# Half of each first score stack issued from ScalarE's queue, with reordered slots and a reordered end

## What was changed

In layer one, jobs 4 to 31, the three transfers of the upper half of the partitions of the first stack leave SP's list and are issued in ACT's list, at the end of slot 5, after the high parts of q and k (`qk_higher`) and a wait for the low ones. The second stack of job 2 gets the same. In slot 0 of the long steps the value projection and its copy stand ahead of the turned maxima. In slot 6 DVE makes the low part of hidden pair 1 after the product of gate and up of pair 2. Where layer two's weights are split, the steps stand in later slots. In the opening some steps change places. At the end DVE takes several copies over from ACT and the last sum from POOL; that sum and its store are made in two halves.

```diff
--- before.py
+++ after.py
@@ -36,7 +36,7 @@
 OPENED = 3
 SHARED = 3
-UPPER_BY_ACT = ((0, 0), (0, 1), (1, 0), (2, 0))
+UPPER_BY_ACT = ((0, 0), (0, 1), (1, 0), (2, 0), (2, 1))
 LAST_ITERATION = JOBS + 3
@@ -505,10 +505,10 @@
                     weigh(i, sl)
                     if sl == 0:
+                        if on(i):
+                            project_v(i)
                         if on(i - 1):
                             max_turn(i - 1, 1)
-                        if on(i):
-                            project_v(i)
                         if on(i - 4, 0):
@@ -577,9 +577,10 @@
                         max_turn(2, 0)
                         project_out(0)
+                    if sl == 6:
+                        turnA(4)
                     if sl == 7:
                         turnB(0)
-                        turnA(4)
@@ -830,6 +831,33 @@
                                        op0=ALU.mult, op1=ALU.mult).then_inc(n.o_normed, 1)
+            def last_take_o(g):
+                wait(dve, n.pv_made, JOBS - 1, 4, g + 1)
+                if g == 0:
+                    wait(dve, n.o_turned, JOBS - 2, 2, 2)
+                V.tensor_copy(oT[:, g, :], o_bank[:, 0:S]).then_inc(n.o_taken, 1)
+
+            def last_attn_high():
+                j = JOBS - 2
+                o = bank(j, "oT")
+                wait(dve, n.a_turned, j, 1, 1)
+                wait(dve, n.out_made, j - 1, 1, 1)
+                V.tensor_copy(ath[:, :, :], o[:, :].rearrange("p (t n) -> p t n", t=KT)).then_inc(n.a_high, 1)
+
+            def last_scale_row():
+                j = JOBS - 4
+                wait(dve, n.scaledB, j, 2, 2)
+                wait(dve, n.rstdB, j, 1, 1)
+                for tt in range(TT):
+                    V.tensor_scalar(x_ffn[:, tt, :], x_ffn[:, tt, :], rstd[1][:, tt:tt + 1], None, ALU.mult)\
+                     .then_inc(n.scaled_row, 1)
+
+            def last_finish(tt):
+                j = JOBS - 1
+                wait(dve, n.scaled_row, j - B, 2, tt + 1)
+                wait(dve, n.shifted, j - B, 1, 1)
+                V.tensor_tensor(out_of(j)[:, tt, :], out_of(j)[:, tt, :], x_ffn[:, tt, :], ALU.add).then_inc(n.finished, 1)
+
             def attn_low(j):
@@ -916,9 +944,9 @@
                     maxima(1, sl)
                     if sl == 0:
+                        low_half(1, 0)
+                    if sl == 1:
                         times_cos(2, 0)
-                    if sl == 1:
-                        low_half(1, 0)
                     if sl == 2:
@@ -950,9 +978,9 @@
                         sumsB(0)
                         qk_lower(3, 1)
+                        scaleA(4)
                     if sl == 6:
                         moments(0, 1, n.msB, True)
-                        scaleA(4)
                     if sl == 7:
@@ -971,8 +999,6 @@
                         if on(i, 0) and i > SHARED:
                             times_cos(i, 1)
-                        if i == B - 1:
-                            low_w1(0)
                         if i == B + 2:
@@ -990,7 +1016,7 @@
                             sumsN(i - 4)
                         if i == B - 1:
-                            low_w1(1)
+                            low_w1(0)
                     if sl == 3:
@@ -1017,13 +1043,14 @@
                         if on(i + 1, 0):
                             qk_lower(i + 1, 0)
+                        if i == B - 1:
+                            low_w1(1)
                     if sl == 6:
-                        if on(i - 3, 0):
-                            hid_lower(i - 3, 1)
                         if on(i - 2, 0):
...
                         if on(i - 3, 0):
                             gate_up(i - 3, 2)
+                            hid_lower(i - 3, 1)
                             gate_up(i - 3, 3)
@@ -1044,6 +1071,8 @@
                         elif on(i + 1):
                             norm_lowA(i + 1)
+                        if i == JOBS:
+                            last_scale_row()
                         if on(i - 3) and i > SHORT:
@@ -1058,6 +1087,8 @@
                         if on(i + 1):
                             qk1_lower(i + 1, 0)
+                        if i == JOBS:
+                            last_take_o(0)
                     if sl == 3:
@@ -1068,13 +1099,23 @@
                         if on(i + 1):
                             qk1_lower(i + 1, 1)
+                        if i == JOBS:
+                            last_take_o(1)
                     if sl == 5:
                         if on(i - 3):
                             moments(i - 3, 1, n.msB, False)
+                        if i == JOBS:
+                            last_attn_high()
                         if on(i - 2):
                             attn_low(i - 2)
-                    if sl == 6 and on(i - 3):
-                        gainB(i - 3)
+                    if sl == 6:
+                        if i == JOBS:
+                            last_take_o(2)
+                        if on(i - 3):
+                            gainB(i - 3)
+                if i == LAST_ITERATION:
+                    for tt in range(TT):
+                        last_finish(tt)
@@ -1139,10 +1180,10 @@
             times_cos(1, 1)
             maxima(0, 6)
+            qk_lower(1, 1)
+            maxima(0, 7)
             sumsA(3)
             moments(3, 0, n.msA, True)
-            qk_lower(1, 1)
-            maxima(0, 7)
             scaleA(3)
@@ -1328,20 +1369,21 @@
                         take_o(0, 3)
                         take_m(1, 1)
+                        build_stack_upper(2, 1)
                     if sl == 2:
                         qk_higher(3, 0)
                     if sl == 3:
+                        attn_high(0)
                         high_half(2, 0)
-                        attn_high(0)
                     if sl == 4:
...
                         qk_higher(3, 1)
                     if sl == 6:
+                        affineA(4)
                         high_half(2, 1)
                     if sl == 7:
                         affineB(0)
-                        affineA(4)
@@ -1356,12 +1398,10 @@
                         if on(i - 2):
                             take_o(i - 2, 3)
+                        if on(i):
+                            take_v(i)
                         if on(i - 1):
                             take_m(i - 1, 1)
-                        if on(i):
-                            take_v(i)
-                        if i == B - 1:
-                            high_w1(0)
                         if i == B + 2:
@@ -1369,8 +1409,8 @@
                         if on(i, 0) and i > SHARED:
                             qk_higher(i, 1)
-                        if i == B - 1:
-                            high_w1(1)
+                    if sl == 2 and i == B - 1:
+                        high_w1(0)
                     if i == SHARED and sl in (1, 2):
@@ -1394,6 +1434,10 @@
                         if on(i + 1, 0):
                             qk_higher(i + 1, 0)
+                        if on(i + 1, 0):
+                            build_stack_upper(i + 1, 0)
+                        if i == B - 1:
+                            high_w1(1)
                     if sl == 7:
@@ -1414,7 +1458,7 @@
                     if sl == 4 and on(i + 1):
                         qk1_higher(i + 1, 1)
-                    if sl == 5 and on(i - 2):
+                    if sl == 5 and on(i - 2) and i != JOBS:
                         attn_high(i - 2)
@@ -1432,18 +1476,18 @@
                         if i == SHORT:
                             norm_highA(i + 1)
-                        if on(i - 4, 1):
+                        if on(i - 4, 1) and i != JOBS:
                             scale_row(i - 4)
-                    if sl == 2 and on(i - 1):
+                    if sl == 2 and on(i - 1) and i != JOBS:
                         take_o(i - 1, 0)
...
                         if on(i):
                             take_m(i, 0)
-                        if on(i - 1):
+                        if on(i - 1) and i != JOBS:
                             take_o(i - 1, 1)
                         if i == SHORT:
                             scaleN(i - 4)
-                    if sl == 6 and on(i - 1):
+                    if sl == 6 and on(i - 1) and i != JOBS:
                         take_o(i - 1, 2)
@@ -1570,7 +1614,7 @@
             def short_step(i):
-                if on(i - 4, 1):
+                if on(i - 4, 1) and i < LAST_ITERATION:
                     finish_row(i - 4)
@@ -1650,7 +1694,7 @@
                     if piece == 1:
                         wait(sp, n.qk_low, j, 4, 2 * t + 2)
-                    for par in (0,) if (j, t) in UPPER_BY_ACT else (0, 1):
+                    for par in (0,) if (j, t) in UPPER_BY_ACT or (t == 0 and SHARED < j < B) else (0, 1):
                         sp.dma_start(*stack_piece(j, t, par, piece)).then_inc(n.stack1 if t else n.stack0, 16)
@@ -1666,8 +1710,10 @@
```

(10 more changed lines are left out.)

## The program it belongs to

```python
# layer one
nx = rmsnorm(x) * weight * (1 + scale(cond)) + shift(cond)
q, k, v = nx @ wq + bq, nx @ wk + bk, nx @ wv + bv      # 16 heads of 16
q, k = rope(q), rope(k)
probs = softmax(q @ k.T / 4)                            # 256 x 256 per head
x = x + (probs @ v) @ wo + bo
nx = rmsnorm(x) * weight2 * (1 + scale2(cond)) + shift2(cond)
x = x + (gelu(nx @ w_gate) * (nx @ w_up)) @ w_down      # width 1024
# layer two
h = gamma(cond) * layernorm(x) + beta(cond)
q, k, v = split(h @ Wqkv.T + bqkv)
h1 = x + (softmax(q @ k.T) / 16 @ v) @ Wp.T + bp
out = h1 + gamma(cond) * layernorm(h1) + beta(cond)
```

## The kernel as it stood

| what | value |
|---|---|
| median of 3 runs | 1864.84 us (1861.8 to 1865.75) |
| the profiled execution | 1861.39 us, span 1859.6 us |
| PE busy, whole span | 1786.1 us (96%) |
| DVE, ACT, POOL busy, whole span | 1395.4 us (75%), 1325.3 us (71%), 445.0 us (24%) |
| 0 to 100 us: PE busy | 72.78 us of 100, granted clock 0.88 |
| 600 to 800 us (layer one): PE, DVE, ACT busy | 197.46, 148.30, 143.31 us of 200, granted clock 1.00, DMA engines 0.47 busy |
| 1500 to 1700 us (layer two): PE, DVE, ACT busy | 200.00, 173.04, 160.71 us of 200 |
| 1800 to 1860 us: PE busy | 41.04 us of 60, granted clock 0.88 |

### Profiler output for the unedited kernel

How to read it: one execution, slowest core, us unless ns; L and a number is a source line. 1 busy time by engine, 2 the same in 40 slices (tenths; PEclk the granted TensorE clock), 3 DMA queues, 4 the chain that set the end, 5 groups by cost and what they waited for, 6 DMA issues and landing times.

```text
span 1859.6 us, 45201 instructions
## 1 busy us (share of the span) xinstructions
PE 1786.1 (96%) x17232; PEld 1461.2 (79%) x17232; DVE 1395.4 (75%) x2521; ACT 1325.3 (71%) x2131; POOL 445.0 (24%) x388
## 2 busy tenths in 40 slices
PE   7789999999999999999999998999999999999996
PEld 6568888888888888888888887888777777777774
DVE  5877777777777777777777775666888888888885
ACT  3576777677766777676777675676787888878775
POOL 1313222323232222323222322000111111111113
PEclk8899999999999999999999998999999999999998
DMA  7744535454444444444544453434777777777773
GB/s 174 163 71 81 94 80 88 92 90 84 85 91 88 88 89 88 82 91 87 92 81 86 89 92 84 79 74 79 151 136 152 137 153 141 147 145 148 140 144 72
DMA packets 133446, 196.58 MB, mean 106 GB/s; under 512 B 21553, under 2 KB 57681, under 8 KB 132850
## 3 DMA queue, kind: packets, MB, share of 16 engines
q1 hardware_dynamic: 132018, 192.13, 53.4%
q10 hardware_dynamic: 1216, 1.57, 0.6%
HBM read 49.86 MB, written 25.23 MB: 40 GB/s over the span
## 4 chain that ended last, share of the span: by engine, by line
PE 43%; issue 31%; DMA 10%; SPq 6%; POOL 4%; DVE 3%; ACT 3%; POOLq 0%; ACTq 0%; DVEq 0%
PE d_banks L289 10%; PE d_banks L291 9%; PE d_banks L290 9%; DMA stack<-qk_hl 8%; SPq L1654 5%; PE s_pair L343 5%; PE o_bank L375 5%; PE d_banks L295 4%; PE t_pair L364 2%; DVE mx L739 2%; POOL rstdb L1515 1%; ACT qk_hl L1250 1%; POOL gated L1548 1%; POOL qk_sw L1548 1%; DMA qk_sw<-qk 1%
## 5 line engine op out<-in xcount | busy, mean ns | idle before, releaser
L739 DVE TENSOR_REDUCE mx<-s_pair 128x4 f32<-128x1024 f32 x508 | 621.4, 1223 | 207.3 <-PE s_pair L343 201.9
L1199 ACT ACTIVATE probs<-t_pair 128x1024 f32<-128x1024 f32 x508 | 521.4, 1026 | 247.8 <-PE t_pair L364 241.2
L289 PE MATMUL d_banks<-nbh,wh 128*128 128x256 f32 x1024 | 299.5, 292 | 0.9 <-DVE qk_hl L872 0.7
L290 PE MATMUL d_banks<-nbh,wl 128*128 128x256 f32 x1024 | 288.5, 282 | 0.0
L291 PE MATMUL d_banks<-nbl,wh 128*128 128x256 f32 x1024 | 287.4, 281 | 0.0
L343 PE MATMUL s_pair<-stack 48*128 48x256 f32 x2032 | 257.9, 332 | 28.0 <-DMA stack<-qk_hl 18.5
L375 PE MATMUL o_bank<-probs,val 128*17 128x256 f32 x4096 | 274.2, 386 | 2.7 <-ACT probs L1199 2.7
L343 PEld LDWEIGHTS s_pair<-stack 48*128 48x128 f32 x2032 | 152.9, 186 | 109.2 <-DMA stack<-qk_hl 26.6
L289 PEld LDWEIGHTS d_banks<-nbh,wh 128*128 128x128 f32 x1024 | 193.3, 189 | 33.5 <-issue 29.3
L364 PE MATMUL t_pair<-stack 49*128 49x256 f32 x2032 | 203.9, 279 | 1.9 <-ACT probs L1199 1.7
L290 PEld LDWEIGHTS d_banks<-nbh,wl 128*128 128x128 f32 x1024 | 193.3, 189 | 0.0
(11 more groups left out here) (138 smaller groups left out, 3769.9 us busy)
## 6 DMA issues: line engine op xcount, KB each, us to landing
stack<-qk_hl SPq DMA_DIRECT2D x756, 128.0 KB, 4.7
qk_sw<-qk SPq DMA_DIRECT2D x256, 64.0 KB, 2.0
x_in<-in_x SPq DMA_DIRECT2D x32, 256.0 KB, 3.4
x_res<-in_x SPq DMA_DIRECT2D x32, 256.0 KB, 2.7
mid<-x_rowed SPq DMA_DIRECT2D x32, 256.0 KB, 4.9
mid_n<-x_nrm SPq DMA_DIRECT2D x32, 256.0 KB, 3.4
x_in<-mid_n SPq DMA_DIRECT2D x32, 256.0 KB, 6.4
x_res<-mid SPq DMA_DIRECT2D x32, 256.0 KB, 5.6
```

Of the source, the lines that this page charges most:

```text
L289: mm(o, ah, bh, start=start and k == 0, stop=False, skip_group_check=True)
L290: mm(o, al, bh, start=False, stop=False, skip_group_check=True)
L739: V.tensor_reduce(mx[:, half, :, s::HALF].rearrange("p q c -> p c q"), pair[:, :, :].rearrange("p c (q k) -> p c q k", q=TT), AX_X, ALU.ma ...
L1199: A(probs[:, g % 2, :, h:h + 2, :].rearrange("p k j q -> p j k q"), pair[:, :, :].rearrange("p c (k q) -> p c k q", k=TT), ACT.Exp, scale= ...
```

## On the chip

New time over old: 1.0098, so slower.

The changed kernel took 1882.47 us (median, 1878.89 to 1884.55) against 1863.32 us before: slower, ratio 1.0098 (95% interval 1.0071 to 1.0124). The profiled execution took 1878.89 us, its span is 1877.1 us. Total busy time hardly moved (PE 1785.6 us, ACT 1320.5 us), so most of the 1% is waiting.

What follows compares the result with a forecast made beforehand. The prediction took PE to be busy almost throughout layer one, interrupted once an iteration by the first score stack. Its terms, 14 - 5 + 2 + 3 = 14 us less, gave 1851 us, between 1840 and 1866 us in 8 cases of 10.

Steps and rivals of the forecast that it cites:

- what the issues cost on ACT: Layer one, slots 6 to 0: about 1.3 us of ACT work an iteration shifts later; 5 us charged over 28 jobs.
- idle time on ACT: ACT in layer one: 1.61 us idle before the next step waiting for DVE, set against 0.8 us waiting and 2.1 us issuing.
- The affine step at the end of ACT's list: Layer one: already holds PE up 3.8 us in six waits; the value projection put earlier covers most of ACT's shift.
- the strongest way to the other side: Layer one: slot 6's exponential too late for PE's transposed scores, 1 us or more lost in 28 iterations, about 1872 us; slower: 0.15.
- the gain at the stack: Layer one's first score stack: last landing some 1 us earlier, more than the 0.6 us waited; 14 of 18.5 us taken off.
- the two ends: Opening and end of the kernel: about 2 us of waits lost at the opening, 3 us taken off at the end.
- the sum: Whole kernel: 14 us at the stack, minus 5 on ACT, plus 2 opening and 3 end, 14 us less, 1851 us.

## Looking back

### Why the prediction was wrong

The prediction was 1851 us, 14 us faster, and between 1840 and 1866 us in 8 cases of 10; the kernel took 1882.47 us, 19 us slower than before and above the range.

**The main cause.** ACT's three DMA issues in slot 5 and a wait of 0.87 us for DVE before them, ahead of the table load and the exponential of slot 6, keep ACT's engine idle for 3.17 us in each of 28 jobs. The exponential had 1.47 us to spare before PE wants its input buffer for the next transposed scores, so PE waits 1.5 us each time, 44.1 us in all. With SP issuing all six transfers again, and everything else of the change kept, the kernel took 1845.84 us, 0.9882 of the time before; with the three issues moved behind that exponential it took 1842.44 us, 0.9870. With only one of the three issued from ACT, the exponential came 1.53 us later and the kernel took 1849.38 us, 0.9902: that much fits in the time to spare.

**The step that failed: what the issues cost on ACT.** The prediction charged 5 us in all for it ("I charge 5 us over the 28 jobs"); it was 44.1 us of new waits on PE, and some 32 to 40 us of the kernel's time. The delay of ACT was sized at 2.9 us (0.8 us of waiting and 2.1 us of issues), near the 3.17 us measured, and then 1.61 us of idle time on ACT were set against it. But that idle time lay behind the exponential of slot 6, at 613.44 us, and PE needed the exponential before that, at 612.51 us. Nor was it time to spare for the steps behind it: it is a wait for DVE, which itself waits for ACT, and when the issues were put into the kernel before with all its old orders, it stayed at 50.9 us in 32 times. The affine step at the end of ACT's list, the one that the prediction looked at, was not the trouble: PE's waits for it fell from 3.8 to 1.9 us. The sentence on the strongest way to the other side named this very wait and lost "1 us or more" in each of 28 iterations, but slower than before had a chance of only 0.15. Its figure of about 1872 us does not follow from its terms either: 28 us lost in place of the gain at the stack, less 5 us at the two ends, is about 1888 us. Two rows of the timeline, the end of the exponential and the start of the transposed scores, would have decided it. It was not that ACT's issues cost more than SP's, as that sentence supposed: three took typically about 2.1 us on ACT, as estimated, and 1.99 us on SP.

**The gain at the stack was over-sized.** 18.5 us in 31 waits was read as 0.6 us an iteration. 8.5 us of it are three waits in the first 90 us; between 200 and 1100 us it is 7.8 us in 23 waits, 0.34 us each, which makes some 10 us over layer one. In the changed kernel 0.7 us is left of them in the same stretch, at least in part because PE, held up by the exponential, came later to the stack; but 14 us were never to be had. What the split itself is worth is small: with the three issues behind the exponential PE waited 10.0 us at the stack between 200 and 1050 us, with SP issuing all six 15.1 us, and the times of these two kernels, 0.9870 (0.9826 to 0.9915) and 0.9882 (0.9859 to 0.9906) of the time before, cannot be told apart. SP's issue time did fall from 4.22 us to 1.99 us, near the 2.1 us forecast.

**The clock was not in the sum.** After four of the 21 new waits between 200 and 1000 us the granted clock fell to about 0.5, 1.2 GHz of 2.4 GHz, for 3 to 4 us; 6.9 us of clock are missing there, and none were before.

**A gain was missed.** The prediction gave nothing to the later slots for the splitting of layer two's weights. Before, ACT stood still for 13.5 us there, waiting for the weights to land; in the changed kernel it does not, and the stretch is 10.7 us shorter. That the one is the cause of the other is read from the traces; no run moved the splitting alone. For the opening 2 us were taken and 1.6 us came; for the end 3 us, and layer two with the end gave 1.8 us.

**The slot orders** do cover a part of ACT's delay, but not the part and not by the order that the prediction named. It credited the value projection, put ahead of the turned maxima, with covering the affine step. Issued from ACT under the old orders, the same transfers brought the kernel to 1982.7 us, 1.0624 of the time before; there PE waited for the affine step hardly more than before (4.7 us against 3.8 us), but DVE waited 3.33 us behind ACT in the iteration looked at, and PE waited 37.8 us behind DVE, against 2.3 us before, for rows that the changed kernel makes ahead of DVE's wait. The orders were not tried one by one. They cover steps behind the exponential, not the exponential.

What DMA: Bandwidth & Descriptors of the Trainium skill says under "Issuing engines are not separate DMA queues", that issuing from several engines saves only the time on the sequencer, agrees with the traces. SP saved 2.2 us of issuing, but the transfers did not land faster: the median from issue to landing stayed at 4.7 us on SP's queue, and on ACT's it was 5.7 us.

### What to carry to other kernels

Here a DMA issue in ACT's list cost 0.6 to 0.7 us of its sequencer, and when ACT had nothing running it stood idle for that time. Put the issues behind a long instruction that is ready to run, not in front of it; here that one step was worth some 40 us of 1882. When an engine gets extra work, measure the time to spare of the very next result that another engine wants from it; idle time further down its list does not count, the less so if it is a wait for an engine that waits for this one. And divide a total of waits by stage before taking an average per iteration.

### What the runs showed of the hardware

- With the issues behind the exponential in ACT's list, ACT's sequencer issued them while its engine ran the table load and the exponential (load from 604.08 us, issues from 604.94 to 608.05 us, exponential from 605.37 to 606.40 us). With the issues ahead of the table load, that load began only 0.37 us after the last of them.
- An issue of a 128 KB transfer took 0.6 to 0.7 us on ACT and on SP alike, but now and then 1.56 us (SP) or 1.58 us (ACT); the cause stays open.
- A switch of ACT's function table cost 1.28 us, and the exponential began 1.29 us after the load's start. ScalarE: Activation LUTs of the Trainium skill ("What ACT_TABLE_LOAD costs") gives about 1283 ns for the load, which agrees, and 1380 ns more for a drain, which these rows do not show; the measurement decides here.
- After a wait of 2.73 us, in an iteration in which PE was otherwise busy throughout, its granted clock fell to about half for 3 to 4 us, and the same after three waits of 1.5 us; after another of 2.48 us, and after most of those of 1.5 us, it stayed at 1.00. With one wait of about 1.5 us an iteration the mean over 800 us was 0.99, with two (1.6 and 1.3 us) it was 0.96.
